# Unread TensorE products with constant operands in three of its waits, in an eight-core hybrid layer kernel

## The edit

A helper issues products of 128 x 128 by 128 x 256 bf16, both operands from `fill`, into a PSUM bank that the next real product there overwrites. They stand in three places: twenty between the turned values and the turned keys, once the values' copies are done; eight between the last spread of rates and the last two projections; and twenty before the turning of the second half's keys in the last layer (the item ahead of own columns), once all of q, k and v are copied out of PSUM. There the bank is taken ahead of the wait for the normed keys.

```diff
+        def keep_running(pe, bank, times):
+
+            for n in range(times):
+                pe.matmul(PS[:, bank, 0:CH // 2], fill[:, 1, 0:P], fill[:, 1], start=True, stop=True)
+
...
             turned(VX, 0, VALUE_TURN[0])
             turned(VX, 1, VALUE_TURN[1])
+            pe.wait_ge(tokens_ready, 4)
+            pe.wait_ge(fill_set, 2)
+            keep_running(pe, VALUE_TURN[0], 20)
             pe.wait_ge(kx_ready, 2)
             pe.wait_ge(tokens_ready, 5)
             turned(KX, 0, KEY_TURN[0])
...
             spread_rates(1)
             spread_rates(2)
+            keep_running(pe, STAGE_BANK[1], 8)
             project(1)
             project(2)
...
             for n, c in L.items:
                 own = L.own and n == 0
+                k = banks.take()
+                if L.own and (n, c) == (1, 1):
+                    pe.wait_ge(L.psum_read, QKV_RES)
+                    keep_running(pe, k, 20)
                 pe.wait_ge(L.qk_normed, NCH if own else c + 1)
-                k = banks.take()
                 if own:
                     own_columns(k, 0)
                     own_columns(banks.take(), 1)
```

## The program it belongs to

```python
x = x + attn_a(layernorm(x))   # controls, convolutions, a delta-rule scan of 8x8 states, a rotating vector scan
x = x + ffn(layernorm(x))      # causal attention (16 heads of 8) and a mixture of 4 experts
x = x + attn_b(layernorm(x))   # q, k, v; a cumulative sum in the Fourier domain
x = x + ffn(layernorm(x))      # the same weights again

# attn_a, one step:
pred = einsum('bhij,bhi->bhj', St, kt)
S_new = at * St + bt * (kt * (vt - pred))
read = einsum('bhij,bhi->bhj', S_new, qt)
# ffn:
q, k = rms(h @ wq.T) , rms(h @ wk.T); v = h @ wv.T
attn = softmax(where(causal, q @ k.T * HD ** -0.5, -inf)) @ v
```

## The kernel as it stood

| | |
|---|---|
| median of 3 runs | 460.49 us (458.35 to 460.57) |
| profiled execution, its own time | 458.13 us |
| its span, slowest core (core 2) | 456.0 us |
| spans of the eight cores | 452.8 to 456.0 us |
| mean granted TensorE clock by core | 0.826 to 0.838 |
| busy: PE, PEld, DVE, ACT, POOL | 354.5, 212.6, 313.4, 264.5, 210.5 us |
| chain that ended last: PE, DVE, ACT, issue, POOL | 41%, 24%, 16%, 8%, 5% |

### One profiled run, no edit

How to read it: one execution, slowest core, us unless ns; L and a number is a source line. 1 busy time by engine, 2 the same in 40 slices (tenths; PEclk the granted TensorE clock), 3 DMA queues, 4 the chain that set the end, 5 groups by cost and what they waited for, 6 DMA issues and landing times.

```text
span 456.0 us, 7002 instructions; the slowest of 8 cores (452.8 to 456.0 us)
## 1 busy us (share of the span) xinstructions
PE 354.5 (78%) x2460; PEld 212.6 (47%) x2460; DVE 313.4 (69%) x737; ACT 264.5 (58%) x515; POOL 210.5 (46%) x292
## 2 busy tenths in 40 slices
PE   4889926966999479852898999899997686658576
PEld 1434514644777479721122222256755463634355
DVE  5858997998378877886395874557237978624644
ACT  1377764464564653473899999765454316358551
POOL 9247795998995890113676444400000220326400
PEclk9999987786556655785599999999999799559969
DMA  6111224302623455075400000000000000410000
GB/s 170 33 48 41 56 44 71 103 2 92 139 84 103 124 158 135 2 96 152 123 1 1 1 1 1 1 1 0 1 1 0 1 1 0 131 44 3 1 1 12
DMA packets 20798, 22.59 MB, mean 50 GB/s; under 512 B 3051, under 2 KB 18075, under 8 KB 20636
## 3 DMA queue, kind: packets, MB, share of 16 engines
q1 hardware_dynamic: 18538, 14.82, 13.3%
q10 hardware_dynamic: 2226, 7.34, 6.1%
HBM read 12.14 MB, written 1.18 MB: 29 GB/s over the span
## 4 chain that ended last, share of the span: by engine, by line
PE 41%; DVE 24%; ACT 16%; issue 8%; POOL 5%; DMA 2%; SPq 1%; ACTq 1%; POOLq 0%; DVEq 0%
ACT PX L2333 8%; PE PS L2175 5%; PE PS L687 5%; PE PS L2168 4%; PE PS L2156 3%; PE PS L2194 3%; POOL PX L2052 3%; PE PS L801 2%; PE PS L2128 2%; DVE qst L2375 2%; POOL PAIR L561 2%; PE PS L877 2%; DVE VW L1320 2%; PE PS L2075 1%; DVE VW L1323 1%
## 5 line engine op out<-in xcount | busy, mean ns | idle before, releaser
L2333 ACT ACTIVATE PX<-PS 128x1024 f32<-128x1024 f32 (+3 forms) x112 | 85.5, 920 | 5.9 <-PE PS L2128 5.8
L2052 POOL TENSOR_TENSOR PX<-PX,maskf 128x256 f32<-128x256 f32 (+1 forms) x48 | 43.4, 926 | 33.1 <-ACT PX L2333 32.9
L2156 PE MATMUL PS<-PX,VA 128*32 128x512 f32 (+9 forms) x640 | 54.0, 430 | 4.1 <-POOL PX L2052 3.9
L2128 PE MATMUL PS<-QS,KS 64*128 64x512 bf16 (+9 forms) x320 | 37.4, 307 | 10.4 <-ACT PX L2333 4.4
L2128 PEld LDWEIGHTS PS<-QS,KS 64*128 64x128 bf16 x320 | 12.2, 96 | 52.9 <-ACT PX L2333 31.7
L2500 DVE RECIPROCAL DEN<-DEN 128x512 f32<-128x512 f32 (+1 forms) x12 | 33.8, 2819 | 0.4
L1835 POOL TENSOR_TENSOR TKV<-QKF,VF 128x260 f32<-128x260 f32 x1 | 1.2, 1210 | 65.9 <-DVE QKF L1778 65.9
L801 PEld LDWEIGHTS PS<-QW,LQK 128*128 128x128 f32 x128 | 25.6, 296 | 0.0
L2168 PE MATMUL PS<-HT,fw 128*128 128x512 f32 (+1 forms) x54 | 23.3, 576 | 2.2 <-ACT HT L509 1.8
L801 PE MATMUL PS<-QW,LQK 128*128 128x32 f32 x128 | 24.9, 353 | 0.0
L2499 DVE LOAD_MASK_SELECT DEN<-PS x12 | 0.2, 14 | 35.1 <-PE PS L2156 34.8
(11 more groups left out here) (374 smaller groups left out, 934.8 us busy)
## 6 DMA issues: line engine op xcount, KB each, us to landing
RB<-rates_d ACTq DMA_DIRECT2D x13, 512.0 KB, 4.7
KS<-QP SPq DMA_DIRECT2D x24, 128.0 KB
RB<-rates_d SPq DMA_DIRECT2D x3, 512.0 KB, 8.3
QS<-QP SPq DMA_DIRECT2D x12, 128.0 KB
LQK<-CY SPq DMA_DIRECT2D x16, 64.0 KB, 2.6
rates_d<-PA SPq DMA_DIRECT2D x1, 1024.0 KB, 4.2
fw<-f_w SPq DMA_DIRECT2D x1, 770.0 KB, 7.4
fmid<-f_mid SPq DMA_DIRECT2D x1, 640.0 KB
```

The source lines that it names most:

```text
L2052: pool.tensor_tensor(block, block, bcast(L.mask[:], 1, 2 * halves), ALU.mult).then_inc(L.probs_masked, 1)
L2128: last = pe.matmul(PS[:, 2 * (u % DEPTH) + side, at:at + w - c0], KS[rows, pair, kt * P:(kt + 1) * P], QS[rows, pair, qc * w + c0:(qc + 1) ...
L2156: last = pe.matmul(PS[32 * h:32 * h + 32, SCORES_BANKS + it % 2, c0:w], VA[g][:, kt, h, :], px[:, i % 2, at:at + w - c0], start=(kt == 0), ...
L2333: act.activation(tile(PX[u % PDEPTH][:]), tile(PS[:, k:k + 2, :]), ACT.Exp).then_inc(L.probs_ready, 1)
```

## Expected

It took three TensorE waits, each bounded differently (the keys' arrival, little idle time at the projections, one queue's placements), and summed 0.7, zero and 0.8 us to 1.5 us: 460.5 becomes 459.0 us, range 456.4 to 461.7.

## Timing with the edit

About level: a run takes 0.42% less time than it did.

| | before | after |
|---|---|---|
| median | 460.53 us | 456.94 us |
| ratio, 95% interval | | 0.9958 (0.9938 to 0.9977) |
| profiled execution, its own time | 458.13 us | 456.63 us |
| its span, slowest core | 456.0 us (core 2) | 454.5 us (core 0) |
| spans of the eight cores | 452.8 to 456.0 us | 446.1 to 454.5 us |

The ratio leaves disturbed runs out and is the figure to go by: 0.42% of 460.5 us is 1.9 us, with an interval of 1.1 to 2.9. The medians stand further apart than that.

A forecast was written before the change was run, and what follows sets the result against it.

The forecast's parts named there:

- The projections, priced at zero: Ahead of the last projections: eight products delay them by up to 0.9 us and may speed them as much, net zero.
- The keys, priced at 0.7 us: Ahead of the turned keys: twenty products bring the clock back early, about 1.3 us saved, counted as 0.7 us.
- The worst case: All three places: products run at 1.2 GHz and end after their inputs, 1.1 us late at the keys, giving 462.5 us.
- the case that the prediction priced as a loss, a clock already down: Turned keys, cores with the clock already fallen: products end near 69.1, one us late, most of the saving lost.
- The own columns, priced at 0.8 us: Last layer: one queue's placements bound the scores; turns' share 0.5 us plus up to 0.5 from shift rows, 0.8 us.
- The rival in which the own columns set the end of their stage: Last layer: the clock holds and own columns set the end, 3.5 us gained there, 456.3 us.

## Looking back

### Why the prediction was right in its sum, and wrong in where the time comes from

The sum was 1.5 us of gain, 460.5 to 459.0 us; the measured ratio of 0.9958 makes it 1.9 us (1.1 to 2.9). That the two lie so near is luck: the two places that were priced at 0.7 and 0.8 us brought nothing clear of noise, and the main cause is the place that was priced at zero. Its eight products bring TensorE's clock up for the stage behind them. With the eight products ahead of the last projections alone the kernel took 0.9952 of the time before (0.9922 to 0.9982), and with the other two parts alone 1.0009 (0.9983 to 1.0035).

**The projections, priced at zero: wrong, and the step that failed.** The prediction set the cost of the eight products, up to 0.9 us of delay, against the speed-up of the eight projections behind them, up to 0.9 us. Both are about right: the delay was 0.4 us on seven of eight cores with this part alone, and the last projections went from 2.08 us on the slowest core of before to 1.06 or 1.16. What was left out is the stage behind, the turns of the rows and the first qkv products of the next layer, which TensorE does in short pieces and which begin at the clock that the projections leave. From the last projections to the next layer's first turned queries and keys the eight cores of before took 11.1 to 14.0 us, the three slowest 12.4, 12.4 and 14.0. With the products it is 11.1 to 11.3 on every core, in the changed kernel and with this part alone; without them, but with the other two parts, it is 12.5 to 14.4 on seven of eight cores.

Some of this comes back before that layer's out-projection. From the first norms of the scan's reads to it, the three slowest cores of before took 91.9, 91.8 and 93.4 us and the five others 90.8 to 91.0; with this part alone all eight took 90.5 to 91.2. So the two traces show 0.7 us for the slowest core of before, 2 to 3 us for a core like the one at 93.4, and a loss of 0.2 for a quick one. That is less than the 2.2 us (0.48% of 459) which the run with this part alone measured. The times on record show where more of it lies: of the 29 executions of before behind that ratio, ten took 460.6 to 462.0 us, with a slowest core of 458.5 to 459.9 us, and of the eight with the eight products none took over 459.0. No such execution of before was profiled. An estimate fits it: core 0 of before, 454.1 us, with the stage times of core 0 of the run with the keys' products alone (3.0 us more at this stage, 0.9 less up to the out-projection, 2.5 more in layers 2 and 3) comes to 458.7. That these executions have such a core is not shown. The rows of one core could not show the spread; the same stretch read on all eight would have.

**The keys, priced at 0.7 us: wrong for the time.** That the turns would be quicker was right (2.0 to 2.7 us on seven of eight cores, 3.6 on one, against 3.5 to 3.7). The worst case, products that still run when the keys come, did not occur in the changed kernel: on its slowest core they started at 62.1 us and not at 64.8, since they wait for the first of the two copies alone, and ended 2.3 us early. But with this part alone the time was 1.0019 of before (0.9991 to 1.0048). Something much larger than the turns happened, on some cores only. In the scan of the first layer, behind the turned keys, three of eight cores in the changed kernel, and six of eight with this part alone, ran at 2.4 GHz for most of a stretch that the others run at 1.2. Busy time and granted clock of core 0 of the changed kernel, which does not:

```profile
115.00:125.00 10.00, 9.22 (x61) 7.17 (x61) 2.97 (x13) 4.91 (x17) 9.69 (x6) 0.50 0.37 103
125.00:135.00 10.00, 9.22 (x61) 7.17 (x60) 7.27 (x27) 6.29 (x22) 9.21 (x14) 0.50 0.30 82
```

And of its core 3, which does:

```profile
115.00:125.00 10.00, 7.07 (x79) 5.93 (x78) 6.88 (x24) 7.95 (x30) 9.69 (x6) 1.00 0.38 99
125.00:135.00 10.00, 7.31 (x67) 5.35 (x67) 8.75 (x30) 5.83 (x23) 8.98 (x19) 0.83 0.45 127
```

At 0.50 PE is 92% busy with 61 products in ten microseconds, at 1.00 it is 71% busy with 79. Those cores are 6 to 7 us ahead at the end of the scan. Which cores have it goes with how the twenty products began. In the three traces that have them, they began at 1.2 GHz on twelve of the 24 cores (the twenty then took 2.5 to 4.5 us in place of 2.4), and eleven of these had the quick scan; of the twelve that began them at 2.4 GHz two had it. So the case that the prediction priced as a loss, a clock already down, is the one that mostly won; what carries it as far as the scan was not tried. Over the runs behind the ratio, 32% of the cores' spans of the changed kernel are under 451 us, and none of before in the runs beside the experiments; the time of the slowest core sees none of it, as nearly always another core has not had it. Alone, this part even lost what it won: all eight cores then took 14.1 to 14.4 us at the stage behind the projections, and 2.5 us more in layers 2 and 3. The Trainium skill, "TensorE: Matmul & The Clock Gate", Part 1, says that the monitor behind the clock looks at a free-running window that is not reset when a kernel starts, so that where a transition falls varies from run to run. The eight cores fit this, as the same instructions on the same chip took 88.4 or 95.1 us, but no run here shows that this is the reason.

**The own columns, priced at 0.8 us: the mechanism right, the gain not seen.** The prediction said that placements issued by one queue without a gap set the end, so that of 8 us of TensorE work only the turns' share and up to 0.5 us more come through. With forty products in place of twenty and the clock up on all eight cores, the way from the keys' turns to the scores, 11.9 to 12.1 us before, was 11.0 to 11.6, and the scores then waited for a placement. In the changed kernel only three of eight cores had the clock up (10.9, 11.2 and 11.3 us), and neither of the two slowest. With this part alone the time was 1.0007 of before (0.9977 to 1.0037), and with forty products in place of twenty 0.9997 (0.9969 to 1.0025). The term in the sum was too large for the slowest core, where twenty products end 3.5 us before the keys come and the clock falls in between, as on five of the eight cores.

**What neither term had: time given back.** On the slowest core of after, layers 2 and 3 took 131.8 us against 130.0 on that of before; four cores of after have this. These four had been 0.7 us quicker than the quick cores of before between the norms and the out-projection (90.2 us), so about 1 us of it is a loss. Between 340 and 350 us the clock was already down for a part, 0.89 on average. Core 0 of after:

```profile
340.00:350.00 10.00, 6.96 (x40) 5.14 (x40) 7.67 (x28) 4.97 (x10) 0.00 (x0) 0.89 0.00 0
```

Core 0 of before, whose first turned queries and keys come within 0.3 us of the same time, at 1.00:

```profile
340.00:350.00 10.00, 7.61 (x51) 5.95 (x50) 7.33 (x28) 4.13 (x8) 0.00 (x0) 1.00 0.00 0
```

With the projections' products alone six of eight cores had 130.1 us and two, neither of them the slowest, 132.4 and 132.5. So this loss does not come with that part on every core; what sets it was not tried.

The rival in which the own columns set the end of their stage, with a forecast of 456.3 us, lies near the measured median of 456.94, and is refuted all the same by the run with forty products, where the stage took 11.0 us or more and not 9.4 or less: a time near a forecast is no evidence for its mechanism.

### What to carry to other kernels

In this kernel the unread products in a wait were worth what the stage behind the wait gained, not what the next few instructions gained; so read the stretch up to the next point that another engine or a queue sets, as the single queue of placements did here. Where each core has its own clock, read every stage on every core before pricing a change: the slowest core is the time, and mending a stage that three of eight cores run slowly was worth more here than letting a few cores run another 7 us faster. Try each place alone, since one of three places here carried the whole gain, and another, alone, went with 2 to 3 us more in stages that it does not touch.

### What the runs showed of the hardware

- TensorE's clock can fall while TensorE is busy all the time. In the run with forty products, core 3, the own columns (32 products of 32 columns, float32, each with its own weights) ran without a gap, and the granted clock fell under them, from 2.4 GHz to 1.2:

```profile
388.00:390.00 2.00, 1.37 (x13) 1.37 (x13) 1.43 (x3) 0.60 (x1) 2.00 (x4) 1.00 0.41 121
390.00:392.00 2.00, 2.00 (x15) 2.00 (x14) 1.30 (x3) 1.28 (x3) 0.71 (x2) 0.70 0.31 89
392.00:394.00 2.00, 2.00 (x11) 2.00 (x11) 0.86 (x3) 0.54 (x2) 0.00 (x0) 0.50 0.72 207
```

- One program has more than one time per core: the same stretch of the scan took 88.3 to 89.2 us or 93.3 to 95.7, and nothing between, over the 64 core records of eight traces, and the quick form appears only where the products ahead of the keys were there (13 of 24 core records).
- The granted clock has a third level in one trace: on two cores of one die it stood at 0.81 from 36 to 60 us, and in later stretches up to 194 us, while the other two cores of that die had 1.00 from 36 to 60 us (the run with forty products ahead of the own columns).
- A 128 x 256 bf16 product in a row of twenty took 0.118 us at 2.4 GHz (2.36 us for twenty).
